# A two-layer decoder on one core: a mixture of experts whose weights come from one comparison and a log-sum taken off in PSUM

**Trace summary.** One profiled execution on the slowest core, in us unless ns is written; L12 is line 12 of the kernel. 1 busy time (PEld: TensorE's weight loads), 2 busy tenths in 40 slices (PEclk: granted clock), 3 DMA queues, 4 the chain that ended last, 5 costly groups with the idle time before them and its releaser, 6 DMA issues. The chain is left out here.

```text
span 2795.6 us, 50734 instructions
## 1 busy us (share of the span) xinstructions
PE 2291.2 (82%) x18576; PEld 1563.5 (56%) x18576; DVE 2238.4 (80%) x3137; ACT 1822.3 (65%) x2545; POOL 1137.7 (41%) x1483
## 2 busy tenths in 40 slices
PE   3688888866666467989999989999899899987699
PEld 1254445432222145667677767676677677766487
DVE  4688888668888647999999989899899899897421
ACT  2577777713444335887888878788788788786211
POOL 2421211115666624554455454554554544532200
PEclk8699999977877678999999999999999999998799
DMA  3000000040000006999999999999999999999100
GB/s 114 0 2 2 1 1 2 1 102 0 1 0 0 1 6 122 198 195 193 197 198 198 200 192 201 191 194 197 195 197 197 194 196 198 186 200 187 53 15 15
DMA packets 1127397, 317.46 MB, mean 114 GB/s; under 512 B 1109168, under 2 KB 1116304, under 8 KB 1126288
## 3 DMA queue, kind: packets, MB, share of 16 engines
q1 hardware_dynamic: 1125344, 312.52, 63.6%
q10 hardware_dynamic: 1808, 1.71, 0.2%
HBM read 18.45 MB, written 2.10 MB: 7 GB/s over the span
## 5 line engine op out<-in xcount | busy, mean ns | idle before, releaser
L1339 ACT ACTIVATE prob<-psS,shift 128x1024 f32<-128x1024 f32 x512 | 574.4, 1122 | 160.2 <-DVE shift L1277 154.2
L1285 DVE TENSOR_TENSOR parts<-prob,parts 128x1024 f16<-128x1024 f32 x512 | 626.9, 1224 | 19.7 <-ACT parts L1349 16.4
L1269 DVE TENSOR_REDUCE lows<-psS 128x1 f32<-128x1024 f32 x512 | 623.0, 1217 | 11.2 <-PE psS L1192 8.7
L1349 ACT CAST parts<-prob 128x1024 f16<-128x1024 f32 x512 | 538.6, 1052 | 70.0 <-DMA partsT<-parts 64.4
L1190 PE MATMUL psS<-k_hi,q_lo 128*128 128x512 f32 x1024 | 442.2, 432 | 87.1 <-ACT prob L1339 80.2
L1206 PE MATMUL psOb<-kv,partsT 128*128 128x130 f16 x4096 | 405.8, 222 | 60.8 <-DMA partsT<-parts 56.7
L1206 PEld LDWEIGHTS psOb<-kv,partsT 128*128 128x128 f16 x4096 | 357.6, 97 | 139.6 <-DMA partsT<-parts 69.7
L1192 PE MATMUL psS<-k_hi,q_hi 128*128 128x512 f32 x1024 | 405.3, 396 | 0.0
L1191 PE MATMUL psS<-k_lo,q_hi 128*128 128x512 f32 x1024 | 405.1, 396 | 0.0
L1207 PE MATMUL psOb<-kv,partsT 128*128 128x66 f16 x4096 | 394.2, 193 | 0.0
L1207 PEld LDWEIGHTS psOb<-kv,partsT 128*128 128x128 f16 x4096 | 361.8, 98 | 0.0
(11 more groups left out here) (255 smaller groups left out, 4096.2 us busy)
## 6 DMA issues: line engine op xcount, KB each, us to landing
q_hi<-rounded SPq DMA_DIRECT2D x64, 128.0 KB, 3.0
k_hi<-rounded SPq DMA_DIRECT2D x64, 128.0 KB, 2.9
partsT<-parts SPq DMA_TRANSPOSE x512, 4.9
rf<-in_rwT SPq DMA_DIRECT2D x1, 2048.0 KB, 11.0
ef<-in_ewT SPq DMA_DIRECT2D x1, 2048.0 KB, 17.4
outw_s<-in_outwT SPq DMA_DIRECT2D x1, 2048.0 KB, 8.4
trig<-in_trig SPq DMA_DIRECT2D x2, 1024.0 KB, 11.1
out_x<-ot SPq DMA_DIRECT2D x16, 128.0 KB, 1.7
```

The lines of the kernel that those rows point to most:

```text
L1269: dve.tensor_reduce(lows[:, n % 2, g:g + 1], psS[:, (2 * n + g) % 3, :], AX_X, ALU.min).then_inc(half_min, 1)
L1285: dve.tensor_tensor(parts[:, s, 1, :], prob[:, g, :], parts[:, s, 0, :], ALU.subtract).then_inc(low_done, 1)
L1339: act.activation(prob[:, g, :], psS[:, (2 * n + g) % 3, :], ACT.Exp, bias=shift[:, n % 2:n % 2 + 1], scale=-1.0).then_inc(exp_done, 1)
L1349: act.copy(parts[:, s, 0, :], prob[:, g, :]).then_inc(high_done, 1)
```

**Timings so far.**

| what | value |
|---|---|
| median of 3 runs | 2795.3 us (2793.1 to 2795.65) |
| profiled execution: own time / span | 2797.04 us / 2795.6 us |
| busy share of the span: PE, DVE, ACT, POOL | 82%, 80%, 65%, 41% |
| mixture, 606.7 to 976.0 us: PE, DVE, ACT, POOL busy | 222.3, 294.9, 144.8, 224.8 us of 369.3 |
| granted clock there (mean over the whole span) | 0.79 (0.929) |
| costliest of the page's mixture groups | L790 POOL, 145.2 us busy, 193.6 us waiting for VectorE's gap |

**Computes.**

```python
h = hidden_states.reshape(T, H)                       # T=2048, H=O=256, E=8
logits = (h @ router_w.T + router_b).reshape(T, O, E)
probs = jax.nn.softmax(logits.astype(jnp.float32), axis=-1)
w, sel = jax.lax.top_k(probs, 2)
w = w / jnp.sum(w, axis=-1, keepdims=True)
c = jnp.zeros((T, E)).at[t_idx, sel].add(w)           # summed over the 256 outputs
expert_out = jnp.einsum('th,eoh->teo', h, expert_w) + expert_b[None, :, :]
final = jnp.einsum('te,teo->to', c, expert_out)
```

**Modification.** The weights are held as two fp32r parts instead of three bf16 parts, so a bank takes 4 fp32r matmuls and one bf16 matmul for the bias; the normalized input is turned into an fp32r tile. A tile's logits and later its expert outputs use the same four banks, and two tiles take turns in the eight banks. VectorE compares the logits with the second best once. TensorE adds a large negative number to all logits below it and subtracts log(exp(best) + exp(second)), in two parts, in PSUM; ScalarE takes the exponentials from PSUM and sums them in the same instruction. GpSimd is left with three additions per tile. In the first attention one of the rounds of casts and remainders is left to the bias alone.

```diff
-    rw3 = [sb(first_layer, f"rw{s}", [P, KD, EO], BF16) for s in range(3)]   # ew3 alike
+    rw2 = [sb(first_layer, f"rw{s}", [P, KD, EO], F32R) for s in range(2)]   # ew2 alike
...
                     if part:
-                        act.wait_ge(rested, 3 * part)
-                    act.copy(rw3[part][:, :, :], rf[:, :, :]).then_inc(cast, 1)
-                    act.copy(ew3[part][:, :, :], ef[:, :, :]).then_inc(cast, 1)
+                        act.wait_ge(rested, 2 + part)
+                    else:
+                        act.copy(rw2[0][:, :, :], rf[:, :, :]).then_inc(cast, 1)
+                        act.copy(ew2[0][:, :, :], ef[:, :, :]).then_inc(cast, 1)
...
+                    if part == 0:
+                        pool.tensor_tensor(rw2[1][:, :, :], rf[:, :, :], rw2[0][:, :, :].bitcast(F32), ALU.subtract).then_inc(rested, 1)
+                        pool.wait_ge(rested, 1)
+                        pool.tensor_tensor(ew2[1][:, :, :], ef[:, :, :], ew2[0][:, :, :].bitcast(F32), ALU.subtract).then_inc(rested, 1)
...
+            def logits(t):
+                for j in range(4):
+                    if t >= 2:
+                        pe.wait_ge((combined, scaled_ready)[j // 2], 4 * (t - 2) + 2 * (j % 2) + 2)
+                    products(bank(t, j), t, rw2, 0, slice(j * BANK, (j + 1) * BANK)).then_inc(logit_ready, 1)
+            def shift(t):
+                for j in range(4):
+                    pe.wait_ge(under_ready, 2 * t + j // 2 + 1)
+                    pe.matmul(bank(t, j), out_of[:, :], under[:, 2 * j:2 * j + 2, :], ...)
+                    pe.wait_ge(high_ready, t + 1)
+                    pe.matmul(bank(t, j), minus[:, :], lse_hi[:, None, :].broadcast_to([P, 2, O]), ...)
+                    pe.wait_ge(low_ready, t + 1)
+                    pe.matmul(bank(t, j), minus[:, :], lse_lo[:, None, :].broadcast_to([P, 2, O]), ...).then_inc(shifted, 1)
+            def experts(t):
+                for j in range(4):
+                    pe.wait_ge(weighed, E * t + 2 * j + 2)
+                    products(bank(t, j), t, ew2, 1, slice(j * BANK, (j + 1) * BANK)).then_inc(expert_ready, 1)
+            logits(0)
+            logits(1)
+            for t in range(NT):
+                shift(t)
+                experts(t)
+                if t + 2 < NT:
+                    logits(t + 2)
...
+            def compare(t, h):
+                dve.tensor_tensor(under[:, 4 * h:4 * h + 4, :], half(t, h),
+                                  second[:, None, :].broadcast_to([P, 4, O]), ALU.is_lt).then_inc(under_ready, 1)
...
+            for t in range(NT + 1):          # VectorE
+                if t < NT:
+                    pairs(t)
+                    fours()
+                if t >= 1:
+                    combine(t - 1)
+                if t < NT:
+                    best_two(t)
+                    compare(t, 0)
+                    add_log(t)
+                    compare(t, 1)
+                    low(t)
...
+            def logarithm(t):
+                act.wait_ge(behind_ready, t + 1)
+                act.activation(grown[:, :], behind[:, :], ACT.Exp).then_inc(act_step.sem, 1)
+                act.wait_ge(act_step.sem, act_step.next())
+                ...
+                act.activation(log[:, :], grown[:, :], ACT.Ln, bias=1.0).then_inc(log_ready, 1)
+            def weigh(t):
+                ...
+                for e in range(E):
+                    if e % 2 == 0:
+                        act.wait_ge(shifted, 4 * t + e // 2 + 1)
+                    act.activation(weight[:, e, :], expert(t, e), ACT.Exp,
+                                   accum_out=csum[:, t % 2, e:e + 1]).then_inc(weighed, 1)
...
+            for t in range(NT + 1):          # ScalarE
+                if t >= 1:
+                    weigh(t - 1)
+                    scale_experts(t - 1)
+                if t < NT:
+                    logarithm(t)
+                if t + 1 < NT:
+                    take_odd(t + 1, 0)
+                if t < NT:
+                    round_lse(t)
+                if t + 1 < NT:
+                    take_odd(t + 1, 1)
```

More of the change, by code:

```diff
@@ L77, in decoder_two_layers @@
     pool_step = Chain(sem("pool_step"))
+    act_step = Chain(sem("act_step"))
     ident = sb(top, "ident", [P, P])
@@ L147, in decoder_two_layers @@
     x1 = sb(first_layer, "x1", [P, NT, D], BF16)
-    rw3 = [sb(first_layer, f"rw{s}", [P, KD, EO], BF16) for s in range(3)]
-    ew3 = [sb(first_layer, f"ew{s}", [P, KD, EO], BF16) for s in range(3)]
+    rw2 = [sb(first_layer, f"rw{s}", [P, KD, EO], F32R) for s in range(2)]
+    ew2 = [sb(first_layer, f"ew{s}", [P, KD, EO], F32R) for s in range(2)]
     b3 = sb(first_layer, "b3", [96, EO], BF16)
@@ L344, in tensor @@
                     if n["exp"] == 0:
-                        pe.wait_ge(cast, 10)
+                        pe.wait_ge(cast, 6)
                     if n["exp"] >= 2:
@@ L531, in gpsimd @@
                     rows = slice(0, 96) if part == 0 else slice(64, 96)
[L532 to L536, removed]
+                    pool.wait_ge(cast, 3 + 2 * part)
+                    if part == 0:
+                        pool.tensor_tensor(rw2[1][:, :, :], rf[:, :, :], rw2[0][:, :, :].bitcast(F32), ALU.subtract).then_inc(rested, 1)
+                        pool.wait_ge(rested, 1)
+                        pool.tensor_tensor(ew2[1][:, :, :], ef[:, :, :], ew2[0][:, :, :].bitcast(F32), ALU.subtract).then_inc(rested, 1)
+                        pool.wait_ge(rested, 2)
                     pool.tensor_tensor(bf[rows, :], bf[rows, :], b3[rows, :], ALU.subtract).then_inc(rested, 1)
-                    pool.wait_ge(rested, 3 * part + 3)
+                    pool.wait_ge(rested, 3 + part)
                 elif kind == "values":
@@ L612, in mixture @@
     def mixture():
+        nonlocal psS, psT, psO, psP, psTb, eight
+        eight.close()
+        banks = ExitStack()
+        quad = [banks.enter_context(nc.psum_tensor(f"psE{b}", [P, 4 * BANK], F32)) for b in range(2)]
+        psT = [quad[1][:, b * BANK:(b + 1) * BANK] for b in range(2)]
+        psTb = [bank.bitcast(BF16) for bank in psT]
         L = ExitStack()
         norm = norm_tiles(L, 1)
-        hB = sb(L, "hB", [P, NT, D], BF16)
-        hBT = sb(L, "hBT", [P, KD, T], BF16)
-        Lg = sb(L, "Lg", [P, 2, E, O])
@@ L618, in mixture @@
-        hi4 = sb(L, "hi4", [P, 4, O])
-        lo4 = sb(L, "lo4", [P, 4, O])
-        tmp = sb(L, "tmp", [P, 2, O])
[L621 to L624, removed]
+        hBT = sb(L, "hBT", [P, KD, T], F32R)
+        N = ExitStack()
+        hB = sb(N, "hB", [P, NT, D], BF16)
+        N.close()
+        odd = sb(L, "odd", [P, 4, O])
+        hi = sb(L, "hi", [P, 4, O])
@@ new lines, in mixture @@
+        lo = sb(L, "lo", [P, 4, O])
+        tmp = sb(L, "tmp", [P, 2, O])
+        best = sb(L, "best", [P, O])
+        second = sb(L, "second", [P, O])
+        behind = sb(L, "behind", [P, O])
+        grown = sb(L, "grown", [P, O])
+        log = sb(L, "log", [P, O])
+        lse = sb(L, "lse", [P, O])
+        lse_hi = sb(L, "lse_hi", [P, O], F32R)
+        lse_lo = sb(L, "lse_lo", [P, O], F32R)
+        under = sb(L, "under", [P, E, O], BF16)
+        weight = sb(L, "weight", [P, E, O], BF16)
@@ L625, in mixture @@
         csum = sb(L, "csum", [P, 2, E])
         scaled = sb(L, "scaled", [P, E // 2, O])
+        out_of = sb(L, "out_of", [P, P], BF16)
+        minus = sb(L, "minus", [P, P], F32R)
         var_ready, root_ready, rows_ready = sem("m_var"), sem("m_root"), sem("m_rows")
         turned, by_vector, by_scalar = sem("m_turned"), sem("m_byv"), sem("m_bys")
-        logit_ready, logit_taken = sem("m_logit_ready"), sem("m_logit_taken")
-        expert_ready, gap_ready, weight_ready = sem("m_expert_ready"), sem("m_gap"), sem("m_weight")
@@ L632, in mixture @@
[L632 to L640, removed]
+        logit_ready, odd_taken, paired = sem("m_logit_ready"), sem("m_odd_taken"), sem("m_paired")
@@ new lines, in mixture, with bank, half @@
+        behind_ready, log_ready, lse_ready = sem("m_behind"), sem("m_log"), sem("m_lse")
+        high_ready, low_ready, under_ready = sem("m_high"), sem("m_low"), sem("m_under")
+        shifted, weighed, expert_ready = sem("m_shifted"), sem("m_weighed"), sem("m_expert_ready")
+        combined, scaled_ready, added = sem("m_combined"), sem("m_scaled"), sem("m_added")
+        def bank(t, j):
+            return quad[t % 2][:, j * BANK:(j + 1) * BANK]
+        def half(t, h):
+            return quad[t % 2][:, 2 * h * BANK:2 * (h + 1) * BANK].rearrange("p (e o) -> p e o", o=O)
@@ L642, in tensor, with expert, products @@
+        def expert(t, e):
+            return quad[t % 2][:, e * O:(e + 1) * O]
         def tensor():
             turn_tensor(hB, identb[:, :], BF16, rows_ready, turned, by_vector, by_scalar)
+            def products(to, t, parts, q, cols):
+                for s in range(2):
+                    for k in range(KD):
```

(193 more changed lines are left out.)

**After the run.** Faster: a run takes 5.5% less time than it did.

The changed kernel takes 2639.9 us (median of 4 runs, 2633.6 to 2642.0) against 2794.2 us before. The ratio is 0.9446, 95% interval 0.9427 to 0.9465: 154 us less.

A forecast was written before the change was run, and what follows sets the result against it. The prediction took a chain across engines, with no engine full, to bound the mixture. Sum: 2795.3 - 110 (mixture tiles) + 5 (filling and last tile) - 18 (first attention) = about 2672 us, range 2635 to 2712.

The forecast's parts named there:

- The main cause: Mixture: removing GpSimd's 9.10 us subtraction, the multiplication behind it and the copies of all logits saves 110 us over sixteen tiles.
- wait for each other's results: Mixture, old tile of 22.62 us: VectorE's comparisons and GpSimd's 9.10 us subtraction over all experts wait for each other.
- I take 15.7 us per tile: Mixture: forecast length of a changed tile, from a chain of about 14.5 us plus 1 to 2.5 us, against 22.62 before.
- Filling two tiles first and the longer last tile: Mixture, start and end: these give back about 5 us of the 110 us saved.
- VectorE's share: Mixture tile: VectorE's added comparisons, combining and small log operations come to about 13 us at 1.22 us per 1,024 elements.
- the exponential, the logarithm and the hand-overs: Mixture tile: two activations at 0.40 us each and the hand-overs bring VectorE's 13 us to about 14.5 us.
- The 1 to 2.5 us for collisions and reloads: Mixture tile: left-over GpSimd collisions or reloads of ScalarE's tables add 1 to 2.5 us to the chain.
- TensorE's term: Mixture tile: 52 matmuls, 40 of them at 0.23 us, take about 12 us and stay under the 15.7 us tile.
- The first attention's term: First attention: a round of two casts and ScalarE's 17.12 us wait disappear before the first exponentials, saving about 18 us.
- The way to end slower: Mixture: clock stays at half speed, 52 matmuls take 24 us, a tile 24.5, total about 2812 us; chance of slower 0.03.

**Why the prediction was right, and which term was too long.**

The forecast was 2672 us within 2635 to 2712; 2639.9 us was measured. Direction and mechanism held, but for one half of a step (below), and the size of one term was off: the saving was 154 us where 123 were forecast, 141 of them in the mixture where 105 were.

**The main cause, as forecast: the mixture's tile fell from 22.62 to 13.64 us, because VectorE hardly collides with GpSimd any more and no longer weighs every logit twice.** In the old kernel, GpSimd's subtractions cut to an eighth took the tile to 18.26 us (2722.5 us in all), and these 4.36 us are what five VectorE operations got shorter, 4.38 us together. The weighing cut to an eighth as well took it to 14.53 us (2665.6 us), by the 3.73 us that the weighing lost. The other way round, two subtractions of the old size put into the new kernel, with nobody waiting for them, took its tile from 13.64 to 20.5 us and the time from 2639.9 to 2743.3 us; 6.2 of these 6.8 us are VectorE's own operations getting longer. These cuts size what left; they are not the change itself, which puts its own work (two compares, a log, the gap's exponential) in their place. What the new order of the banks and the reading of logits from PSUM are worth by themselves, no run shows. Of the collisions about 0.43 us per tile is left: the addition that makes the log-sum takes 0.85 us beside GpSimd's last addition, where it took 0.42 in the first tile.

**The step that was partly wrong: that VectorE and GpSimd "wait for each other's results".** GpSimd did wait for VectorE, 7.93 us in the tile for the gap between the best and the second. But in a steady tile VectorE never waited for the subtraction: it ended at 711.60 us and the weighing began at 716.65. What it cost was the collision, 4.71 us for a maximum that takes 1.22 alone. The ring that set the old tile ran through VectorE and ScalarE: compare and weigh, sum the weights, scale, copy the next logits.

**The mis-sized term: "I take 15.7 us per tile"; it measured 13.64.** The 2.06 us per tile are 33 us over 16 tiles, and the whole miss is 32. (Filling two tiles first and the longer last tile gave back about 2 us where 5 were forecast: 16 tiles at 8.98 us are 143.7, and 141.4 were saved.) VectorE's share was near: about 13 us forecast, 12.21 busy. But the exponential, the logarithm and the hand-overs were added behind it to 14.5 us, though VectorE's first compare, 1.22 us, runs while ScalarE works; only 1.08 us of waiting is left, a reload of ScalarE's tables included. The 1 to 2.5 us for collisions and reloads came on top, and that was too much: with the logarithm replaced by an exponential, so that no table is reloaded, the tile was still 13.27 us. The reloads are worth 0.37 us there, because the time that they free runs into GpSimd's addition.

**TensorE's term was near.** About 12 us per tile, under the rest, was forecast; 12.93 us is busy in 13.64, and it doesn't set the tile alone. With three bf16 parts again it does: 15.06 busy in a tile of 15.24 us. That run took 2680.7 us, so the two-part weights are worth 41 us, 15.2 of them before the mixture and 25.6 in it.

**The first attention's term was nearly right:** 18 us forecast, 15.7 measured. The first casts begin 2.0 us earlier in the changed kernel's profile, ahead of any changed work (43.23 against 45.25 us); runs differ by that much there, as the old kernel with its subtractions cut began them at 43.07 us. So about 14 us come from the rounds. The bias rounds that stay still collide: VectorE's copy at 82.96 us takes 3.72 us beside GpSimd's subtraction, 0.42 us at 102.71 without it.

**The way to end slower did not occur.** It needed TensorE at half speed through the mixture; the granted clock was 1.00 in the tile, the 2.4 GHz level, where the old tile had 0.80 with 8.5 us of TensorE idle in it. Only at the start of the stage, from 582.95 to 587.0 us, was it 0.50, the 1.2 GHz level.

**What to carry to other kernels.**

Price an operation by its shortest row and look at what ran beside the long ones: a VectorE operation of one shape with two durations, 1.22 and 4.71 us, is time that can be won without touching that operation, by taking GpSimd's work away or by reading one operand from PSUM. In a ring of engines, lay short dependent steps beside independent work before adding them up; what counts is the wait that is left, 1.08 us here and not the two activations and a reload. And when one engine gets 9 us faster, look at the next one: three bf16 parts would have stopped the tile at 15.24 us.

**What the runs showed of the hardware.**

While GpSimd subtracted 128x2048 from SBUF to SBUF (9.2 us for two), VectorE's operations on two fp32 SBUF operands stretched from 0.41 to 4.30 and from 0.69 to 2.53 us. A maximum that read one operand from PSUM stayed at 0.68 us. The stretch looks like a wait rather than a slower run: in the old tile the subtraction ended at 711.60 us, and the maximum begun beside it at 707.98 ended at 712.69, 1.09 us later, where it takes 1.22 alone. Whether the old weighing, on bf16 in SBUF, is held up in the same way is not shown: GpSimd worked beside it only for the first 0.55 us (its additions, until 717.20 us), and it took 4.90 instead of 4.49 us. The Trainium skill, page "SBUF — State Buffer", section "SBUF: two separate sides", says that VectorE and GpSimd share a pair of SBUF ports as an exclusive lock and that a VectorE operation with two SBUF inputs needs it. The traces agree in the fp32 rows: 0.41 to 4.30 us with two SBUF inputs, 0.68 us unchanged with one of them in PSUM.

Each change between exponential and logarithm reloaded ScalarE's tables: two loads of 1.28 us in every tile, 32 in the mixture.

A matmul of 512 columns followed the one before by about 0.23 us in fp32r (1502.13 to 1502.36 us in the kernel before) and 0.22 us in bf16 (703.14 to 703.36 us with three bf16 parts in the changed kernel), so two fp32r parts were cheaper for TensorE than three bf16 parts (12.93 against 15.06 us busy per tile).
